# A fused attention, state-space and feed-forward layer on one core: side products of even steps moved behind the score halves

### What does this kernel compute?

```python
x = x + xattn(layernorm(x), ctx)      # 16 heads of 16; softmax over 4096 keys; projections Wq, Wkv, Wo
x = x + mamba(layernorm(x))           # in_proj, 4-tap convolution, silu, 16-state scan, gate, out_proj
x = x + bitlinear_ffn(layernorm(x))   # quantised rows, ternary weights, relu(g)**2 * u
```

### What does the change do?

In an even step TensorE took the step's side products first and then the scores. Now it takes them after the second score half and in front of `pv`. Odd steps keep their order.

```diff
                         if s % 2:
                             pass2(b, h, s, 0)
                             for U in ahead[0]:
                                 pass1(U)
-                        for bb, use in BANKS[b].get((h, s), []):
-                            fill(bb, use)
+                            for bb, use in BANKS[b].get((h, s), []):
+                                fill(bb, use)
                         if s % 2 == 0:
                             for U in ahead[0]:
                                 pass1(U)
                             pass2(b, h, s, 0)
                             for U in ahead[1]:
                                 pass1(U)
                         pass2(b, h, s, 1)
                         if s % 2:
                             for U in ahead[1]:
                                 pass1(U)
+                        else:
+                            for bb, use in BANKS[b].get((h, s), []):
+                                fill(bb, use)
                         if T and T % 2 == 0:
                             pv(T)
```

### What did one profiled run look like?

How to read it: one execution, slowest core, us unless ns; L and a number is a source line. 1 busy time by engine, 2 the same in 40 slices (tenths; PEclk the granted TensorE clock), 3 DMA queues, 4 the chain that set the end, 5 groups by cost and what they waited for, 6 DMA issues and landing times.

```text
span 1273.5 us, 23686 instructions
## 1 busy us (share of the span) xinstructions
PE 1087.6 (85%) x8772; PEld 578.8 (45%) x8772; DVE 1039.4 (82%) x1913; ACT 916.8 (72%) x1922; POOL 576.6 (45%) x305
## 2 busy tenths in 40 slices
PE   6898999999989989999989899899989888872654
PEld 3454555555544445455444445455444334441221
DVE  7787888777889997886889997886889998626975
ACT  4486777876879987776879987786878886734422
POOL 5121036821059998211069998111069994002630
PEclk9898999999999999999999999999989999876995
DMA  4677566466345555445446555444446552010210
GB/s 134 98 123 171 103 101 100 84 98 129 55 94 128 120 124 116 71 91 106 73 84 132 125 113 108 82 100 77 88 71 118 89 94 53 1 60 22 74 38 8
DMA packets 67524, 116.36 MB, mean 91 GB/s; under 512 B 18129, under 2 KB 44625, under 8 KB 60849
## 3 DMA queue, kind: packets, MB, share of 16 engines
q1 hardware_dynamic: 67408, 114.85, 47.3%
HBM read 60.12 MB, written 1.18 MB: 48 GB/s over the span
## 4 chain that ended last, share of the span: by engine, by line
PE 56%; DVE 20%; issue 7%; POOL 7%; ACT 6%; DMA 3%; SPq 2%; DVEq 0%; POOLq 0%
PE ps_o L745 14%; PE ps_s L732 13%; PE ps_m L720 11%; DVE mx L1241 7%; PE misc L767 3%; PE misc L781 3%; DVE wbuf L1446 2%; DVE hs L1446 2%; PE misc L828 2%; POOL xc L1201 2%; PE misc L795 2%; ACT prob L943 2%; POOL hs L1194 1%; PE misc L850 1%; DVE xc L1425 1%
## 5 line engine op out<-in xcount | busy, mean ns | idle before, releaser
L1241 DVE TENSOR_REDUCE mx<-ps_m 128x1 f32<-128x512 f32 x1024 | 654.0, 681 | 137.7 <-PE ps_m L720 134.5
L943 ACT ACTIVATE prob<-ps_s 128x512 f32<-128x512 f32 x1024 | 564.2, 598 | 205.6 <-PE ps_s L732 200.4
L732 PE MATMUL ps_s<-qp,kp 98*128 98x256 bf16 x2048 | 401.3, 278 | 23.0 <-ACT prob L943 22.4
L720 PE MATMUL ps_m<-kp,qp 96*128 96x512 bf16 x1024 | 388.0, 388 | 20.1 <-DVE mx L1241 14.7
L732 PEld LDWEIGHTS ps_s<-qp,kp 98*128 98x128 bf16 x2048 | 171.1, 99 | 277.3 <-ACT prob L943 160.5
L745 PE MATMUL ps_o<-prob,v_all 128*17 128x256 f32 x4096 | 279.2, 391 | 0.7 <-ACT prob L943 0.7
L1165 POOL TENSOR_TENSOR kpart<-krest,kpart 128x512 bf16<-128x512 f32 x55 | 64.1, 1166 | 199.7 <-ACT kpart L984 196.3
L1158 POOL TENSOR_TENSOR krest<-krest,kpart 128x512 f32<-128x512 f32 x28 | 32.7, 1167 | 266.7 <-ACT kpart L966 266.7
L745 PEld LDWEIGHTS ps_o<-prob,v_all 128*17 128x17 f32 x4096 | 95.4, 98 | 110.0 <-issue 57.9
L720 PEld LDWEIGHTS ps_m<-kp,qp 96*128 96x128 bf16 x1024 | 101.3, 99 | 75.5 <-DVE mx L1241 40.7
L1123 POOL TENSOR_TENSOR xbuf<-u_s,bc 128x1024 f32<-128x1024 f32 x32 | 78.5, 2454 | 122.0 <-DVE u_s L1417 102.1
(11 more groups left out here) (226 smaller groups left out, 1196.4 us busy)
## 6 DMA issues: line engine op xcount, KB each, us to landing
kp<-kpart SPq DMA_DIRECT2D x378, 128.0 KB, 3.3
ctx_c<-in_ctxT SPq DMA_DIRECT2D x109, 256.0 KB, 3.3
bc<-bc_scratch SPq DMA_DIRECT2D x128, 128.0 KB, 3.6
qp<-qpart SPq DMA_DIRECT2D x384, 8.0 KB, 3.2
wbuf<-in_winT SPq DMA_DIRECT2D x4, 1024.0 KB, 6.6
x_next<-in_x SPq DMA_DIRECT2D x8, 256.0 KB, 3.4
wbuf<-in_woutT SPq DMA_DIRECT2D x3, 512.0 KB, 4.7
wbuf<-in_wgT SPq DMA_DIRECT2D x2, 512.0 KB, 4.4
```

The lines of the kernel that those rows point to most:

```text
L720: mm(ps_m[:, U % 3, :], qp[0:SROWS, slot, t * P:(t + 1) * P], kp[0:SROWS, slot, c * 512:(c + 1) * 512], start=True, stop=True).then_inc(s_ ...
L732: last = mm(ps_s[:, i % 2, j * NQ:(j + 1) * NQ], kp[0:MROWS, slot, k * P:(k + 1) * P], qp[0:MROWS, slot, :], start=True, stop=True)
L943: f(prob[:, T % 3, half * 512:(half + 1) * 512], ps_s[:, i % 2, :], ACT.Exp).then_inc(s_exp, 1)
L1241: v.tensor_reduce(mx[:, head % 2, t, c:c + 1], ps_m[:, U % 3, :], AX_X, ALU.max).then_inc(s_red, 1)
```

### How fast was the old version?

| | before |
|---|---|
| median of three runs | 1282.02 us (1280.93 to 1286.47) |
| the profiled execution, its span | 1275.3 us, 1273.5 us |
| TensorE matmul busy | 1087.6 us, 85% |
| VectorE busy | 1039.4 us, 82% |
| ScalarE busy | 916.8 us, 72% |
| GpSimd busy | 576.6 us, 45% |
| TensorE and VectorE busy, 60 to 295 us | 225.28 and 185.43 of 235 us, granted clock 0.99 |
| TensorE and VectorE busy, 295 to 1150 us | 762.41 and 721.46 of 855 us, granted clock 0.97 |
| chain of work that ended last | TensorE 56%, VectorE 20%, GpSimd 7%, ScalarE 6% |

### What was predicted before the run?

TensorE was taken to set the pace where the change acts. 1282 us plus 19 of new waits minus 9 won back gave 1292 us, between 1270 and 1312; slower by over 0.5% had chance 0.55.

### What happened to the run time?

Slower: a run takes 0.63% more time than it did.

| | before | after |
|---|---|---|
| median | 1280.85 us (20 runs, 1275.41 to 1287.69) | 1289.05 us (20 runs, 1282.99 to 1298.71) |
| ratio to before, 95% interval | 1 | 1.0063 (1.0043 to 1.0083) |
| the profiled execution, its span | 1273.5 us | 1288.6 us |
| its mean granted TensorE clock | 0.949 | 0.951 |

The kernel got slower by 8 us.

A forecast was written before the change was run, and what follows sets the result against it.

The forecast's parts named there:

- New waiting of 0.1 us in 190 even steps, 19 us: Even steps with a side product, about three in each of 64 heads: 0.1 us of new TensorE waiting each, 19 us.
- The wait is ScalarE's: Even step's score halves: TensorE comes at 209.01 and 209.45 us, their buffers come free from ScalarE's exponentials at 208.88 and 209.42.
- a margin of 0.03 us at the second score half: Light stretch, even step: the second half's score buffer comes free at 209.42 us, TensorE comes at 209.45, before any hand-over.
- VectorE's ring of three buffers for the bound products a part only at the head's end: Head's end: VectorE reduces until 661.96 us, and the even step's second bound product needs that buffer, so TensorE stops there.
- Most of the 27.3 us of idle time ahead of the head sums won't come back: Head sums: scores could fill TensorE's 27.3 us idle, but most stays lost, as TensorE would stop at the second bound product.
- The rival by which it would come back, at 1255 us: Waits before the head sums are hidden, new waits near zero: 27 us back, 1255 us; chance of faster by over 0.5%: 0.22.
- 9 us back from late operands of other products: Late transposes and projections of the middle part: some 9 us of TensorE waiting come back.

### Why was the prediction right?

The forecast was 1292 us, slower by 10 us; the kernel took 1289.05 us against 1280.85, slower by 8.2.

Some terms for what follows: a pair is an odd step and the even step behind it; a bound product is one `pass1`, whose result VectorE reduces to maxima; a light head is one of heads 8 to 11 of the first batch row, where the state-space and feed-forward parts don't run and three of the four pairs hold side products of the attention.

**The main cause of the outcome.** In the old order the side product stood between the scores and bound products of the odd step and those of the even step, and during it VectorE reduced the bounds and ScalarE took the exponentials that TensorE needs next. Without it TensorE comes to the second bound product and the second score half of the even step too early, waits, and does the side product afterwards. In a light head that is 0.08 us for each of three side products, 14.09 to 14.34 us. With VectorE's reductions over half of the columns the light heads still lost 0.19 us to the old order with the same cut, with ScalarE's exponentials over half of the columns 0.24, with both -0.01 (13.82 to 13.81): either engine is enough to hold TensorE, and both must be quick for the loss to go. With only the attention's side products moved behind the scores, and the others left in front, the kernel took 1303.22 us, ratio 1.0176, which sizes this loss at some 22 us (18 to 27 by the interval).

**New waiting of 0.1 us in 190 even steps, 19 us: right in kind and in size.** The kernel has 186 such steps. The light pairs lost 0.08 us each. The 147 steps whose side products are all of the attention lost some 22 us, 0.15 us each on the mean; where VectorE also runs scans the wait was longer, up to 1.94 us ahead of a K projection.

**The wait is ScalarE's: the step that was incomplete.** The argument went from the exponentials, with a margin of 0.03 us at the second score half, and gave VectorE's ring of three buffers for the bound products a part only at the head's end. With the new order the wait in the light pairs is VectorE's first: the first reduction of a pair starts 0.42 us behind its matmul and takes 0.69, and the matmul starts 0.23 behind the odd step's first score half, so the buffer comes free 1.34 us behind that half. The fourth bound product of the pair is due there six slots behind it, at 1.32 us, and starts at 1.40. The exponentials come to the same point within hundredths of a microsecond: with the reductions halved the second score half waited for them. With the exponentials halved alone the new order gained nothing: 1288.27 us.

**Most of the 27.3 us of idle time ahead of the head sums won't come back: right.** That idle time fell to 1.7 us, and the wait of the bound products for VectorE rose from 14.7 to 43.1 us. 19.1 us of it stand in the very steps that hold the head sums, where there were none; the rest of the rise is in other steps, where this idle time did not lie. The rival by which it would come back, at 1255 us, did not happen.

**9 us back from late operands of other products: right in kind.** The ratios 1.0063 with all products late and 1.0176 with only the attention's differ by 14 us, give or take 5. One source shows in the waits: ahead of the transposes TensorE was idle for 18.5 us and is now for 8.0, of which 5.5 came up anew at the bound products of the same steps. In the profiled executions heads 0 and 1 of the later batch rows are 7 us shorter with all products late than with only the attention's; where the other half lies was not found. By their middle values this term and the one of the new waits were both too small, by some 5 and 3 us, and that the sum came within 2 us of the measured change is in part luck; the intervals don't exclude the forecast's sizes.

**What stays open.** How much of the loss outside the light heads is VectorE's and how much ScalarE's was not separated: with both answers quick the orders were 4.5 us apart by the medians, with intervals that overlap. Some 3.7 us of it lie in five heads where ScalarE makes parts of a K projection ahead of its exponentials, and heads in which VectorE runs scans lose too; in both the engine is late for work that was not shortened. With the side products in the middle of the step the kernel took 1287.50 us (1.0044): the waits for VectorE fell to 31.4 us and those for ScalarE rose to 37.2, which fits either engine being enough, but the time by itself would fit a cost of the later place as well. A kernel with the attention's products in front, as in the old order, and only the others late was not run.

### What carries over to other kernels?

In this kernel a piece of work that waits for nobody was worth most where its engine would else arrive early at results of the others; moved behind the next dependent work, it turned from cover into an addition. Before such a move, count for every buffer that the dependent work needs when it comes free with the piece taken out, for every engine that frees one: here two of them came due within some hundredths of a microsecond of each other's limit, and relaxing one alone left the loss of the new order where it was (9.3 and 14.2 us behind the old order with the same cut). And a wait that vanishes from one line should be looked for at the next wait of the same engine: 25.6 us left the head sums, and 19.1 appeared at the bound products of the same steps.

The Trainium skill, page "Perfetto Trace Analysis", section "Optimization Strategy", says that the same gap repeating on the engine that should be saturated can mean too few buffers for the next tile. The trace of after agrees as far as it goes: in the light heads 0.19 us stand ahead of the same weight load in pair after pair, at a ring of three buffers; no run had more of them. The run with the reductions halved adds that the gap then moves to the next ring, the two score buffers (0.25 us ahead of their weight load).

### What was not expected of the hardware?

A short wait may be followed by more loss than itself. After the 1.55 us that TensorE stood at a bound product in head 9 of the second row, the profile shows a lower granted clock for some 4.5 us. The windows of after around it: stretch, its length, TensorE's busy time and instructions, granted clock, share of the DMA engines, GB/s.

```profile
467.80:469.80 2.00, 0.45 (x4) 1.00 0.23 35
469.80:472.00 2.20, 2.20 (x7) 0.61 0.00 0
472.00:474.30 2.30, 2.30 (x18) 0.63 0.04 6
474.30:477.00 2.70, 2.40 (x24) 1.00 0.96 234
```

The clock was 1.00, that is 2.4 GHz, during the wait, 0.61 and 0.63 on the mean behind it (the lower level is 1.2 GHz), and then 1.00 again. The K projection took 1.91 us there and 1.02 in the same place before. This is part of why that head grew by 2.8 us. It doesn't follow every such wait: after another of 1.55 us ahead of a bound product, which ended at 948.04 us, the clock stayed at 1.00 up to 954 us. What tells the two apart is not shown. Over the whole span the clock was the same in both kernels, 0.949 and 0.951, so it doesn't explain the difference between them.
